# The last aggregation of a two-layer graph convolution, computed in two halves of 256 columns per row tile

## The diff under test

Each tile of the last stage is computed as two halves: the 16 blocks for columns 0 to 255 into one bank, then the same 16 blocks with the same weights for columns 256 to 511 into another. Four banks take turns (2, 3 for even tiles, 4, 5 for odd). A matmul covers 256 columns in place of 512, and there are 1536 in place of 768. VectorE adds each half to `res` by itself, and the counts waited for are doubled accordingly.

```diff
@@ sync: store(v)
-                sp.wait_ge(s_o, v + 1)
+                sp.wait_ge(s_o, 2 * v + 2)
@@ tensor
-            pe.wait_ge(s_z, H + 1)
-            aggregate(SPLIT3 + 1, FIRST, 0, fresh=2 * NT)
-            aggregate(SPLIT3 + 2, FIRST + 1, 1)
+            def feature_half(h, bank, par, fresh=None):
+
+                cols = slice(h * (D // 2), (h + 1) * (D // 2))
+                for k in range(NT):
+                    if fresh is not None:
+                        pe.wait_ge(s_ahi, fresh + k + 1)
+                        pe.wait_ge(s_alo, fresh + k + 1)
+                    m = slice(k * P, (k + 1) * P)
+                    ins = product(acc[:, bank, 0:D // 2], (blk_hi[:, par, m], blk_lo[:, par, m]),
+                                  (act_hi[:, k, cols], act_lo[:, k, cols]), k == 0, k == NT - 1)
+                ins.then_inc(s_acc, 1)
+
+            def out_tile(split, par, fresh=None):
+                pe.wait_ge(s_bhi, split)
+                pe.wait_ge(s_blo, split)
+                feature_half(0, FIRST + 2 * par, par, fresh)
+                feature_half(1, FIRST + 2 * par + 1, par)
+
+            pe.wait_ge(s_z, H + 2)
+            out_tile(SPLIT3 + 1, 0, fresh=2 * NT)
+            pe.wait_ge(s_z, H + 4)
+            out_tile(SPLIT3 + 2, 1)
             with pe.Fori(1, NT // 2) as i:
-                pe.wait_ge(s_o, 2 * i - 1)
-                aggregate(SPLIT3 + 2 * i + 1, FIRST, 0)
-                pe.wait_ge(s_o, 2 * i)
-                aggregate(SPLIT3 + 2 * i + 2, FIRST + 1, 1)
+                pe.wait_ge(s_o, 4 * i - 2)
+                out_tile(SPLIT3 + 2 * i + 1, 0)
+                pe.wait_ge(s_o, 4 * i)
+                out_tile(SPLIT3 + 2 * i + 2, 1)
@@ scalar
-                split_kept(2 * i, 0, i + 1, (s_acc, TILE3 + 2 * i - 1))
-                split_kept(2 * i + 1, 1, i + 1, (s_acc, TILE3 + 2 * i))
+                split_kept(2 * i, 0, i + 1, (s_acc, TILE3 + 4 * i - 2))
+                split_kept(2 * i + 1, 1, i + 1, (s_acc, TILE3 + 4 * i))
@@ vector
-            def take_out(v, bank):
-                dve.wait_ge(s_acc, TILE3 + v + 1)
-                nc.vector.tensor_tensor(res[:, v, :], acc[:, bank, :], res[:, v, :], ALU.add).then_inc(s_o, 1)
+            def take_out(v, par):
+                for h in range(2):
+                    cols = slice(h * (D // 2), (h + 1) * (D // 2))
+                    dve.wait_ge(s_acc, TILE3 + 2 * v + h + 1)
+                    nc.vector.tensor_tensor(res[:, v, cols], acc[:, FIRST + 2 * par + h, 0:D // 2], res[:, v, cols],
+                                            ALU.add).then_inc(s_o, 1)
```

More of the change, by code:

```diff
@@ L947, in _ @@
             split_tile(SPLIT3 + 1, 1)
-            def take_out(v, bank):
-                dve.wait_ge(s_acc, TILE3 + v + 1)
-                nc.vector.tensor_tensor(res[:, v, :], acc[:, bank, :], res[:, v, :], ALU.add).then_inc(s_o, 1)
+            def take_out(v, par):
[4 more added lines that the diff above has]
+                                            ALU.add).then_inc(s_o, 1)
             dve.wait_ge(s_res, NT)
             with dve.Fori(1, NT // 2) as i:
-                take_out(2 * i - 2, FIRST)
+                take_out(2 * i - 2, 0)
                 split_tile(SPLIT3 + 2 * i, 0)
-                take_out(2 * i - 1, FIRST + 1)
+                take_out(2 * i - 1, 1)
                 split_tile(SPLIT3 + 2 * i + 1, 1)
-            take_out(NT - 2, FIRST)
-            take_out(NT - 1, FIRST + 1)
+            take_out(NT - 2, 0)
+            take_out(NT - 1, 1)
 _INS = ['x', 'adj', 'L0_gnn_weight', 'L0_gnn_bias']
```

## The computation

```python
def reference(x, adj, L0_gnn_weight, L0_gnn_bias):
    h = jnp.maximum(_layernorm(x, axis=-1), 0.0)
    x = x + (adj @ (h @ weight) + bias)               # layer 1
    h = jnp.maximum(_layernorm(x, axis=-1), 0.0)
    # layer 2
    A = (adj + adj.T) * 0.5 + jnp.eye(N)
    deg = jnp.sum(A, axis=1)
    dinv = jnp.where(deg > 0, deg ** (-0.5), 0.0)
    L = dinv[:, None] * A * dinv[None, :]
    return x + (adj @ L) @ h                          # x is 2048 x 512, adj is 2048 x 2048, float32
```

## Baseline

| | value |
|---|---|
| time, median of 2 runs | 604.27 us (604.25 to 604.29) |
| span of the profiled execution | 601.0 us |
| time of that execution | 604.25 to 604.29 us, 3.3 us more than its span |
| PE busy | 585.7 us, 97% of the span, 2602 matmuls |
| PEld (weight loads, overlap PE) busy | 483.9 us, 81%, 2602 loads |
| DVE (VectorE) busy | 311.9 us, 52% |
| ACT (ScalarE) busy | 257.6 us, 43% |
| granted TensorE clock, 400 to 590 us | 1.00 of full speed |
| PE busy, 400 to 590 us | 190.0 of 190 us |
| DVE and ACT busy, 460 to 560 us | 26.9 and 17.2 us |

### One profiled run, no edit

The page is one execution under the profiler, slowest core; times in us unless marked ns, Lnnn a source line. Parts: engine busy times, 40 slices in busy tenths (PEclk is TensorE's granted clock), DMA queues, the critical chain, the costliest instruction groups (busy, mean ns, idle before and its releaser), DMA issues.

```text
span 601.0 us, 9068 instructions
## 1 busy us (share of the span) xinstructions
PE 585.7 (97%) x2602; PEld 483.9 (81%) x2602; DVE 311.9 (52%) x452; ACT 257.6 (43%) x831; POOL 71.1 (12%) x77
## 2 busy tenths in 40 slices
PE   7699999999999999999999999999999999999996
PEld 6588887888888888888888888888888888888885
DVE  5777757775665755985645435453531322313220
ACT  4365789886876864443331522143711212112110
POOL 3744012231232222000000000000000000000000
PEclk9799999999999999999999999999999999999999
DMA  7444189976667538799997676532143342343201
GB/s 192 110 101 105 70 202 268 280 221 184 174 214 195 175 133 215 168 236 219 221 219 196 194 201 186 165 99 110 40 148 146 105 145 99 109 153 97 95 17 35
DMA packets 71938, 93.82 MB, mean 156 GB/s; under 512 B 5744, under 2 KB 54896, under 8 KB 67824
## 3 DMA queue, kind: packets, MB, share of 16 engines
q1 hardware_dynamic: 71920, 93.61, 56.5%
HBM read 72.61 MB, written 20.97 MB: 156 GB/s over the span
## 4 chain that ended last, share of the span: by engine, by line
PE 90%; DMA 3%; DVE 3%; ACT 2%; SPq 1%; issue 1%; DVEq 0%; ACTq 0%
PE acc L343 29%; PE acc L345 29%; PE acc L344 29%; DMA nat<-in_adj_dram 2%; PE acc L352 1%; ACT blk_hi L530 1%; DMA nat<-in_L_gnn_weight_dram 1%; ACT acc L540 1%; SPq L187 1%; SPq L182 0%; DVE tr L749 0%; DVE blk_lo L757 0%; DVE hT_lo L734 0%; DVE stats L710 0%; DVE ln_t L715 0%
## 5 line engine op out<-in xcount | busy, mean ns | idle before, releaser
L343 PE MATMUL acc<-act_hi,blk_hi 128*128 128x512 f32 (+1 forms) x768 | 299.0, 389 | 1.6 <-DVE blk_lo L757 1.6
L345 PE MATMUL acc<-act_hi,blk_lo 128*128 128x512 f32 (+1 forms) x768 | 298.8, 389 | 0.0
L344 PE MATMUL acc<-act_lo,blk_hi 128*128 128x512 f32 (+1 forms) x768 | 298.8, 389 | 0.0
L343 PEld LDWEIGHTS acc<-act_hi,blk_hi 128*128 128x128 f32 x768 | 144.2, 188 | 32.2 <-issue 2.4
L345 PEld LDWEIGHTS acc<-act_hi,blk_lo 128*128 128x128 f32 x768 | 144.2, 188 | 30.0
L344 PEld LDWEIGHTS acc<-act_lo,blk_hi 128*128 128x128 f32 x768 | 144.2, 188 | 29.8
L757 DVE TENSOR_TENSOR blk_lo<-tr,blk_hi 128x1024 fp32r<-128x1024 f32 (+2 forms) x64 | 109.8, 1716 | 84.8 <-ACT blk_hi L621 51.3
L530 ACT ACTIVATE blk_hi<-tr 128x128 fp32r<-128x128 f32 x256 | 75.3, 296 | 23.0 <-PE acc L345 20.3
L675 ACT CAST blk_hi<-tr 128x2048 fp32r<-128x2048 f32 x16 | 30.6, 1914 | 125.4 <-PE acc L345 125.4
L621 ACT CAST blk_hi<-tr 128x1024 fp32r<-128x1024 f32 x32 | 33.6, 1051 | 104.7 <-PE acc L345 100.6
L951 DVE TENSOR_TENSOR res<-acc,res 128x512 f32 (+1 forms) x16 | 11.1, 692 | 105.6 <-PE acc L345 105.6
(11 more groups left out here) (58 smaller groups left out, 286.2 us busy)
## 6 DMA issues: line engine op xcount, KB each, us to landing
nat<-in_adj_dram SPq DMA_DIRECT2D x64, 256.0 KB, 5.4
adj_t_blocks<-tr SPq DMA_DIRECT2D x16, 1024.0 KB, 3.9
nat<-in_adj_dram SPq DMA_DIRECT2D x128, 128.0 KB, 3.3
tr<-adj_t_blocks SPq DMA_DIRECT2D x32, 512.0 KB, 5.1
tr<-adj_t_blocks SPq DMA_DIRECT2D x16, 1024.0 KB, 4.8
out_dram<-res SPq DMA_DIRECT2D x64, 64.0 KB, 1.6
nxt<-in_x_dram SPq DMA_DIRECT2D x28, 128.0 KB, 2.6
nat<-in_L_gnn_weight_dram SPq DMA_DIRECT2D x1, 768.0 KB, 4.9
```

The lines of the kernel that those rows point to most:

```text
L343: nc.tensor.matmul(dst, w[0], a[0], start=first, stop=False)
L344: nc.tensor.matmul(dst, w[0], a[1], start=False, stop=False)
L345: return nc.tensor.matmul(dst, w[1], a[0], start=False, stop=last)
```

## A guess before measuring

The prediction took TensorE to bound the last stage and summed 604.3 + 10.2 (matmul overhead) + 1.5 (wait) - 0.3 (shorter last addition) = 615.7 us. It predicted 615.5 us, range 605 to 633.

## Measured

Run time went up by 1.8%.

The changed kernel takes 614.8 us (median of 2, 614.75 to 614.84) against 604.27 us before: ratio 1.0179, 95% interval 1.0160 to 1.0199, slower by 10.5 us. The forecast was 615.5 us.

What follows compares the result with a forecast made beforehand.

Steps and rivals of the forecast that it cites:

- the 13.3 ns go with the columns: Last stage: a half costs 113.3 ns, nothing is lost, kernel about 606 us; no separate chance given.
- with each matmul or its load: Last stage: a half costs 120 ns, so 1536 matmuls add 10.2 us; taken as likelier.
- the weight load just hides: Last stage: loads start 0.11 us apart, though recorded as 0.19 us, so should just be hidden, with nothing to spare.
- The rival: Last stage: recorded load counts, 0.19 us a matmul, stage 292 us, kernel about 722; slower by over 2% had chance 0.46.
- The wait for z at the start of the stage: First half of tile 0: block 15 wanted at 427.8 us, its low part ready at 429.30, TensorE waits some 1.5 us.
- The gain at the end: End of the kernel: the last addition covers half the columns and saves at most 0.35 us of 0.69.

## Looking back

### Why the prediction was right

The kernel became 10.5 us slower (604.27 to 614.8 us), by the traces 11.8 us, and the forecast was 11.2.

The main cause is the count of matmuls, each with a weight load of its own. The last stage streams the same 16 x 48 x 512 columns, but in 1536 matmuls in place of 768, and each costs its columns at 2.4 GHz (granted clock 1.00 in this stage) plus 13.3 ns. Before, 512 columns were spaced 226.7 ns, after, 256 columns 120.0 ns, and a run with pieces of 384 columns gave 173 ns: 213.3, 106.7 and 160 ns of streaming, each with 13.3 over. 768 times 13.3 ns are 10.2 us (10.4 when counted from the first start to the last, which leaves out the shorter last matmul). The prediction left open whether the 13.3 ns go with the columns (nothing lost, 606 us) or with each matmul or its load, took the second as likelier, and had this term right. It gave no measurement for that choice, so on this point it was a guess that held: in the profile of the kernel before, all matmuls on the split parts have 512 columns, so it could not decide. Matmul and load are not told apart by any run either, as every matmul has its own load before (2602 of each) and after (3370 of each).

That the weight load just hides was read rightly from two loads 0.11 us apart in the trace before, though each is recorded as 0.19 us. The rival, that the recorded 0.19 us would set the pace (722 us), did not come: the loads overlap in their records, and PEld at 100% busy in the new stage did not mean that it was the bound. Pieces of 288 and 224 columns showed it: those of 224 were spaced 111.5 ns, under the 120 of 256 columns. With 384 and 128 columns those of 128 were spaced 110.5 ns on average and not the 66.7 of columns plus 13.3, and the kernel took 648.77 us. So 256 columns stand only 10 ns above the bound of the load.

The Trainium skill (TensorE: Matmul & The Clock Gate, "Back-to-back issue gap") says that in a stream of loads and matmuls both set the spacing, which these runs bear out; the spacing it gives for a lone matmul, columns over 2.4 plus 2.5 ns, makes an estimate of 109.2 ns for 256 columns, and the trace measured 120.0, which decides here.

The wait for z at the start of the stage was forecast at 1.5 us and cost 1.8. All of tile 0's blocks are now wanted within 5.8 us in place of 10.9, and the low part of the last one is ready at 429.3 us in both traces. With the two halves of each block computed one after the other the stage's matmuls took 184.19 us in place of 185.99, so the wait is shown. TensorE stopped twice, for each of the last two blocks, and the later stop sets what is lost. The forecast was 0.3 us short: it counted the matmul that waited from 422.4 us and not 422.33, left out 0.14 us of issue between the release and the restart, and took the first matmul after it as no slower than the others, where the next start came after 0.19 us in place of 0.12.

The gain at the end, one addition of half the columns, was put at no more than 0.35 us and was 0.27 us: the last addition took 0.42 us in place of 0.69. No other wait of TensorE showed in the stage; VectorE did 32 additions of 0.42 us in place of 16 of 0.69 and stayed at 28% busy in the middle of the stage.

What remains open is what the 13.3 ns are made of. With 64 weight columns in place of 128 they were 10.0 ns in a profiled execution at 256 columns, but 16.7 ns at 512 (kernel before with the loads of its last stage cut to 64 columns, 606.55 us, ratio 1.0044), so they are neither fixed whatever the load nor in proportion to it.

### What to carry to other kernels

Where TensorE is the bound, the spacing of the starts of its matmuls, less the columns at the granted clock, is a price paid for each matmul (here always with a weight load of its own); multiply it by the matmuls that a finer cut adds before weighing what the cut saves at the end, here 10.2 us against 0.27. Cutting only the last tile would add 48 x 13.3 ns = 0.6 us by the same sum, an estimate that no run tested, still more than the 0.27 us. Finer pieces also ask for their inputs earlier: look where the first tile meets a producer that is only just ahead.

### What the runs showed of the hardware beyond expectation

- The recorded duration of a weight load says little of its rate: 190 ns each, and 110.5 ns apart at the closest (128 weight columns, 128 moving). One load can probably come in ahead: the first matmul of 128 columns after those of 384 was followed after 0.06 us. On the way back the first of 384 was followed after 0.23 us in place of 0.17; why is not shown.
- In matmuls of 256 columns with fewer weight columns than 128 the time scatters. With 64, ten executions took 603.35 to 616.2 us (the five shorter alone 603.35 to 609.9) and with 32 nine took 605.87 to 613.33, at unchanged granted clocks (0.989 to 0.994), while the kernel before kept within 601.35 to 605.12.
- Half the weight columns made matmuls of 512 columns no faster: 230.0 ns on average, varying from 224 to 236, against an even 226.7.
